# Small work of the middle blocks over more steps, later TensorE jobs behind VectorE's results, and most norms on GpSimd

### Which function is being tuned?

```python
x = x + xattn0(ctx, ctx, _layernorm(x))          # queries from x, keys and values from ctx, then @ Wo.T + bo
x = x + ffn0(_layernorm(x))
x = x + xattn1(_layernorm(x), ctx, ctx, mask)    # masked softmax, biases on q, k, v
x = x + ffn1(_layernorm(x))

def ffn0(x):                                     # s_len is 4 and there are 16 heads, so each head
    cap = s_len // n_head                        # takes cap = 0 tokens and outs is zero
    ...
    y = t + outs
    return layernorm(y) * ln_g + ln_b

def ffn1(x):
    h = bit_linear(x, w1)                        # x rounded to 8 bits by its row's max, w1 to -1, 0, 1
    h = depthwise_conv1d(h.transpose(0, 2, 1), conv_w, conv_b).transpose(0, 2, 1)   # three taps along the sequence
    return bit_linear(silu(h), w2)               # the same rounding again
```

### Which lines change?

1. A table `FFN` gives the steps of the layer 1 feed-forward part for each block. For block 3 it now runs from 7.5 to 31 steps after the block's end instead of 7 to 18, for block 5 from 7 to 23 instead of 7 to 18. Blocks 6 and 7 keep their steps. In blocks 3 and 5 `back_x` comes after `round_x`, and `spread_scale` after `xq_t` by half a step or more.
2. The task `silu` is parted: ScalarE's tanh is now `tanh`, and VectorE's product stays `silu`, each with a step of its own.
3. A table `CHAIN` gives the steps from a block's end through output projection, normalisations and the next layer's query. After block 0 they are as before, with `proj_q` at 14 and `read_q` at 17. After blocks 1, 2 and 4 `proj_q` goes from 14 to 16.5, `write_q` from 15 to 17.5 and `read_q` from 17 to 19.5 (block 4's chain feeds block 7). The tasks between come up to 2 steps later.
4. In layer 0 the `norm`, `x_t`, `proj_q` and `read_q` of blocks 2 and 4 themselves come one to two steps later.
5. All norms except three of the 20 (`DVE_NORMS`) are done by GpSimd, with the same instructions, in a helper `normalise`.

```diff
+CHAIN = {
+    0: (1, 1.5, 3, 4, 5, 6, 8, 9, 11, 12, 13, 14),
+    1: (1, 2, 4, 5.5, 6, 7.5, 8, 9.5, 11.5, 13, 15, 16.5),
+    3: (1, 1.5, 3, 4, 5, 6) + 6 * (0,),
+}
+
+
...
+def ffn_steps(max_x, xq, up, tap, conv, tanh, silu, hid, max_h, scale, round_1, hq, down):
+
+    return ([("max_x", 0, max_x)] + xq + [("up", t, s) for t, s in enumerate(up)] + [("tap", t, s) for t, s in enumerate(tap)]
+            + [("conv", c, s) for c, s in enumerate(conv)] + [("tanh", t, s) for t, s in enumerate(tanh)]
+            + [("silu", t, s) for t, s in enumerate(silu)] + [("hid_t", t, s) for t, s in enumerate(hid)]
+            + [("max_h", t, s) for t, s in enumerate(max_h)] + [("scale_h", 0, scale), ("round_h", 0, scale), ("round_h", 1, round_1)]
+            + [("hq_t", t, s) for t, s in enumerate(hq)] + [("down", 0, down), ("store", 0, down + 0.5)])
+
+
+def near(late):
+
+    return ffn_steps(7, [("round_x", 0, 7.5), ("spread_scale", 0, 8), ("xq_t", 0, 8.5)], (9.5, 10), (10, 10.5),
+                     (10.5, 11, 11.5, 12), (12, 13), (12, 13), (14 + late, 14.5 + late), (14.5 + late, 15 + late),
+                     15.5 + 1.5 * late, 16 + 1.5 * late, (16.5 + 1.5 * late, 17 + 1.5 * late), 29.5 if late else 18)
+
+
...
+FFN = {
+    3: ffn_steps(7.5, [("round_x", 0, 8.5), ("back_x", 0, 9.5), ("xq_t", 0, 10.5), ("spread_scale", 0, 11)], (12.5, 13.5), (14.5, 15.5),
+                 (15, 16, 17, 18), (18.5, 20.5), (19.5, 21.5), (24, 25), (25, 26), 26.5, 28, (29, 29.5), 31),
+    5: ffn_steps(7, [("round_x", 0, 8), ("back_x", 0, 8.5), ("xq_t", 0, 10), ("spread_scale", 0, 10.5)], (11.5, 12), (12.5, 13),
+                 (12.5, 13.5, 14, 15), (14.5, 16), (15.5, 16.5), (18, 18.5), (18.5, 19), 19.5, 20.5, (21.5, 22), 23),
+    NB - 2: near(4),
+    NB - 1: near(0),
+}
 
...
-            add(s + (1 if k > 1 else 0.5), "norm", k, 0)
+            add(s + (2 if k > 1 else 0.5), "norm", k, 0)
         add(s + 2, "proj_k", k, 1)
         add(s + 2, "split_k", k, 1)
         if layer == 0:
-            add(s + 2.5, "x_t", k, 0)
+            add(s + (4 if k > 1 else 2.5), "x_t", k, 0)
         add(s + 3, "write_k" if k >= EXPANDED else "move_k", k, 0)
         if layer == 0:
-            add(s + 3.5, "proj_q", k, 0)
-            add(s + 3.5, "split_q", k, 0)
-            add(s + 4, "write_q" if k >= EXPANDED else "move_q", k, 0)
+            q = s + (5.5 if k > 1 else 3.5)
+            add(q, "proj_q", k, 0)
+            add(q, "split_q", k, 0)
+            add(q + 0.5, "write_q" if k >= EXPANDED else "move_q", k, 0)
             add(s + 4 if k > 1 else -5 + k, "add_bo", k, 0)
...
-                add(max(s + 7, free) if k > 1 else -4, "read_q", k, 0)
+                add(max(s + 9, free) if k > 1 else -4, "read_q", k, 0)
         e = PER_BLOCK * (k + 1)
-        add(e + 1, "out_t", k, 0)
-        add(e + 1.5, "out_t", k, 1)
-        add(e + 3, "heads_t", k, 0)
-        add(e + 4, "proj_o", k, 0)
-        add(e + 5, "stats", k, 1)
-        add(e + 6, "norm", k, 1)
+        steps = CHAIN[3 if layer else 0 if k == 0 else 1]
+        (out0, out1, heads, proj, stats1, norm1, stats2, norm2, stats_q, norm_q, x_q, proj_q) = [e + n for n in steps]
...
-            add(e + 8, "stats", k, 2)
-            add(e + 9, "norm", k, 2)
-            add(e + 11, "stats", k1, 0)
-            add(e + 12, "norm", k1, 0)
-            add(e + 13, "x_t", k1, 0)
-            add(e + 14, "proj_q", k1, 0)
-            add(e + 14, "split_q", k1, 0)
-            add(e + 14, "add_bo", k1, 0)
-            add(e + 15, "write_q", k1, 0)
-            add(max(e + 17, free), "read_q", k1, 0)
+            add(stats2, "stats", k, 2)
+            add(norm2, "norm", k, 2)
+            add(stats_q, "stats", k1, 0)
+            add(norm_q, "norm", k1, 0)
+            add(x_q, "x_t", k1, 0)
+            add(proj_q, "proj_q", k1, 0)
+            add(proj_q, "split_q", k1, 0)
+            add(proj_q, "add_bo", k1, 0)
+            add(proj_q + 1, "write_q", k1, 0)
+            add(max(proj_q + 3, free), "read_q", k1, 0)
         else:
...
+            for name, t, step in FFN[k]:
+                add(e + step, name, k, t)
+                if name == "max_x" and k >= NB - 2:
+                    add(e + step, "back_x", k, 0)
...
+DVE_NORMS = (("norm", 0, 0), ("norm", 1, 0), ("norm", NB - 1, 1))
...
+        def normalise(eng, unit, task):
+
+            kind, k, t = task
+            layer, b = BLOCKS[k]
+            dst, m = norm_target(k, t), NTH[task] % NM
+            src = z if (layer == 0 and t == 2) else res[:, b, :, :]
+            eng.wait_ge(rstd_done, NTH[task] + 1)
+            if t == 0:
+                before = [q for q in JOB if q[0] == "x_t" and BLOCKS[q[1]][0] == layer and NTH[q] < NTH[("x_t", k, 0)]]
+                if before:
+                    eng.wait_ge(filled, JOB[before[-1]] + 1)
+            if layer == 0 and t == 1 and b:
+                eng.wait_ge(ffn0_added, b)
+            for i in range(QT):
+                ins = unit.tensor_scalar(dst[:, i, :], src[:, i, :], moments[m][:, i, 0:1], rstd[m][:, i:i + 1],
+                                              ALU.subtract, ALU.mult)
+            ins.then_inc(norm_done, 1)
...
-                    elif kind == "norm" and t == 2:
+                    elif kind == "norm" and task not in DVE_NORMS:
+                        normalise(pool, nc.gpsimd, task)
+                        if t < 2:
+                            continue
...
-                    elif kind == "silu":
+                    elif kind == "tanh":
...
-                    elif kind == "norm":
-                        layer, b = BLOCKS[k]
-                        dst, m = norm_target(k, t), NTH[task] % NM
-                        src = z if (layer == 0 and t == 2) else res[:, b, :, :]
-                        dve.wait_ge(rstd_done, NTH[task] + 1)
-                        if t == 0:
-                            before = [q for q in JOB if q[0] == "x_t" and BLOCKS[q[1]][0] == layer and NTH[q] < NTH[("x_t", k, 0)]]
-                            if before:
-                                dve.wait_ge(filled, JOB[before[-1]] + 1)
-                        if layer == 0 and t == 1 and b:
-                            dve.wait_ge(ffn0_added, b)
-                        for i in range(QT):
-                            ins = nc.vector.tensor_scalar(dst[:, i, :], src[:, i, :], moments[m][:, i, 0:1], rstd[m][:, i:i + 1],
-                                                          ALU.subtract, ALU.mult)
-                        ins.then_inc(norm_done, 1)
+                    elif kind == "norm" and task in DVE_NORMS:
+                        normalise(dve, nc.vector, task)
```

More of the change, by code:

```diff
@@ L85, in schedule @@
             if layer == 0:
-                add(max(s + 7, free) if k > 1 else -4, "read_q", k, 0)
+                add(max(s + 9, free) if k > 1 else -4, "read_q", k, 0)
         e = PER_BLOCK * (k + 1)
-        add(e + 1, "out_t", k, 0)
-        add(e + 1.5, "out_t", k, 1)
-        add(e + 3, "heads_t", k, 0)
-        add(e + 4, "proj_o", k, 0)
-        add(e + 5, "stats", k, 1)
-        add(e + 6, "norm", k, 1)
+        steps = CHAIN[3 if layer else 0 if k == 0 else 1]
+        (out0, out1, heads, proj, stats1, norm1, stats2, norm2, stats_q, norm_q, x_q, proj_q) = [e + n for n in steps]
+        add(out0, "out_t", k, 0)
+        add(out1, "out_t", k, 1)
+        add(heads, "heads_t", k, 0)
+        add(proj, "proj_o", k, 0)
+        add(stats1, "stats", k, 1)
+        add(norm1, "norm", k, 1)
         if layer == 0:
@@ L97, in schedule @@
             free = PER_BLOCK * (old + 1) if old is not None else -99
-            add(e + 8, "stats", k, 2)
-            add(e + 9, "norm", k, 2)
-            add(e + 11, "stats", k1, 0)
-            add(e + 12, "norm", k1, 0)
-            add(e + 13, "x_t", k1, 0)
-            add(e + 14, "proj_q", k1, 0)
-            add(e + 14, "split_q", k1, 0)
-            add(e + 14, "add_bo", k1, 0)
-            add(e + 15, "write_q", k1, 0)
-            add(max(e + 17, free), "read_q", k1, 0)
-        else:
[L109 to L138, removed]
```

### What did one profiled run look like?

How to read it: one execution, slowest core, us unless ns; L and a number is a source line. 1 busy time by engine, 2 the same in 40 slices (tenths; PEclk the granted TensorE clock), 3 DMA queues, 4 the chain that set the end, 5 groups by cost and what they waited for, 6 DMA issues and landing times.

```text
span 333.9 us, 14761 instructions
## 1 busy us (share of the span) xinstructions
PE 272.4 (82%) x6274; PEld 186.9 (56%) x6274; DVE 255.9 (77%) x683; ACT 218.1 (65%) x457; POOL 102.0 (31%) x220
## 2 busy tenths in 40 slices
PE   3229899889998989999888689999999689877432
PEld 1103367566665657797656366797776366544221
DVE  5218999999987887877797977878789986463773
ACT  3004398669787876867686756867667685795453
POOL 6837836005433942452150100453110100100100
PEclk9999799999999999999999979999999999999755
DMA  4625895600621473043307100043300000000000
GB/s 131 162 74 163 172 283 175 116 4 20 168 76 36 145 148 99 5 124 72 102 2 177 17 2 21 4 140 56 99 4 3 3 2 20 4 2 3 2 16 18
DMA packets 20375, 23.98 MB, mean 72 GB/s; under 512 B 2358, under 2 KB 17622, under 8 KB 19542
## 3 DMA queue, kind: packets, MB, share of 16 engines
q1 hardware_dynamic: 19484, 22.31, 25.9%
q10 hardware_dynamic: 826, 0.72, 0.8%
HBM read 13.44 MB, written 9.37 MB: 68 GB/s over the span
## 4 chain that ended last, share of the span: by engine, by line
PE 57%; DVE 17%; issue 7%; ACT 6%; POOL 5%; DMA 5%; ACTq 1%; SPq 0%; DVEq 0%; POOLq 0%
PE st L874 18%; PE pv L928 14%; PE sm L874 11%; PE side L874 10%; DVE masked L708 4%; DMA qst<-q_scratch 3%; DVE row_max L705 2%; ACT probs L580 2%; PE side L1017 2%; DVE y L836 1%; ACTq L356 1%; ACT o_raw L587 1%; DMA q_scratch<-q_parts 1%; DMA ctx_sb<-ctxT 1%; DVE y L843 1%
## 5 line engine op out<-in xcount | busy, mean ns | idle before, releaser
L580 ACT ACTIVATE probs<-st 128x512 f32<-128x512 f32 x256 | 149.0, 595 | 50.7 <-PE st L874 48.6
L874 PE MATMUL sm<-kst,qst 128*32 128x512 bf16 x1024 | 113.5, 392 | 19.6 <-DMA qst<-q_scratch 13.3
L874 PE MATMUL st<-qst,kst 128*32 128x256 bf16 x2048 | 113.0, 275 | 0.8 <-ACT probs L580 0.8
L708 DVE CUSTOM_DVE_ANT_0 masked<-sm,mask_max 128x512 bf16<-128x512 f32 x128 | 85.5, 686 | 21.0 <-PE sm L874 19.9
L705 DVE TENSOR_REDUCE row_max<-sm 128x1 f32<-128x512 f32 x128 | 82.2, 684 | 23.4 <-PE sm L874 21.8
L874 PEld LDWEIGHTS st<-qst,kst 128*32 128x32 bf16 x2048 | 69.7, 97 | 31.8 <-ACT probs L580 4.1
L928 PE MATMUL pv<-probs,vst 128*32 128x256 f32 x1024 | 84.1, 384 | 2.5 <-ACT o_raw L587 2.0
L874 PE MATMUL st<-mask_exp,id 128*32 128x512 bf16 x512 | 56.8, 380 | 1.8 <-ACT probs L580 1.8
L874 PEld LDWEIGHTS sm<-kst,qst 128*32 128x32 bf16 x1024 | 37.9, 98 | 28.3 <-DMA qst<-q_scratch 14.1
L928 PEld LDWEIGHTS pv<-probs,vst 128*32 128x32 f32 x1024 | 35.1, 110 | 13.9 <-ACT o_raw L587 6.6
L547 POOL CAST max_parts<-row_max 128x8 bf16<-128x8 f32 x32 | 6.5, 202 | 106.5 <-DVE row_max L708 81.9
(11 more groups left out here) (121 smaller groups left out, 344.7 us busy)
## 6 DMA issues: line engine op xcount, KB each, us to landing
kst<-k_scratch SPq DMA_DIRECT2D x14, 384.0 KB, 5.9
k_scratch<-k_parts SPq DMA_DIRECT2D x7, 384.0 KB, 2.9
qst<-q_scratch SPq DMA_DIRECT2D x14, 192.0 KB, 6.2
k_scratch<-k_parts SPq DMA_DIRECT2D x7, 256.0 KB, 2.9
q_scratch<-q_parts SPq DMA_DIRECT2D x7, 192.0 KB
k_scratch<-k_parts SPq DMA_DIRECT2D x10, 128.0 KB, 3.0
q_scratch<-q_parts SPq DMA_DIRECT2D x7, 128.0 KB
ctx_sb<-ctxT SPq DMA_DIRECT2D x2, 256.0 KB, 3.0
```

What stands on the lines that cost most here:

```text
L580: nc.scalar.activation(probs[step % NP][:, 2 * odd:2 * odd + 2, :], st[half % NST][:, :, :], ACT.Exp, scale=SCALES[layer]).then_inc(exp_do ...
L708: nc.vector.tensor_tensor_reduce(masked[:, n % 2, :], sm[count % NSM][:, :], mask_max[:, n // HG, :], 1.0, MASK_EXP, ALU.add, ALU.max, m_o ...
L874: ins = nc.tensor.matmul(out[c:c + 32], lhsT[:, c:c + 32], rhs, start=start, stop=stop)
```

### How fast was the old version?

| | |
|---|---|
| median of three runs (lowest, highest) | 335.72 us (332.91, 339.03) |
| the profiled execution's own time | 335.67 us |
| its span | 333.9 us |
| TensorE matmul busy | 272.4 us, 82% |
| VectorE busy | 255.9 us, 77% |
| ScalarE busy | 218.1 us, 65% |
| GpSimd busy | 102.0 us, 31% |
| granted TensorE clock, mean | 0.957 |

### What did the forecast say?

The prediction took TensorE to bound the middle, with VectorE just as full in the squeezed feed-forward parts. It summed 335.7 - 7 - 1 + 4 = 331.7 us, between 325.5 and 338.5.

### Faster or slower?

New time over old: 1.031, so slower.

The changed kernel takes 346.55 us (344.54 to 347.99) against 336.46 us (332.91 to 339.38) for the kernel before: a ratio of 1.031, interval 1.027 to 1.036. The profiled execution took 345.72 us, its span is 342.9 us.

What follows compares the result with a forecast made beforehand.

Steps and rivals of the forecast that it cites:

- the price of the norms on GpSimd: Norms leaving VectorE gain 1 us elsewhere; slower norms on GpSimd, in order with its splits, may add to the wait.
- the squeezed feed-forward parts: Behind blocks 3 and 5, the wider schedule and norms leaving VectorE bring back 7 of TensorE's 12.3 us idle.
- the query of block 7: Projected 2.5 steps later, its load lands at about 246.8 us, and all score work waits some 4 us.
- The strongest way to the other side: GpSimd's norms take twice VectorE's time, queries of blocks 3 and 7 land over 5 us late, giving 338 us.

### Why was the prediction wrong?

The prediction was 331.7 us, between 325.5 and 338.5; measured were 346.55 us. The main cause of the outcome: 17 norms on GpSimd and two loads that came too late cost 6%, and the spread feed-forward steps give back 3%. With the feed-forward steps alone the kernel took 326.98 us (ratio 0.971); the whole change took 346.55 us (1.031). With all norms put back on VectorE the whole change took 337.52 us (1.001), and with the two late loads put right as well 325.59 us (0.966). The step that failed is the price of the norms on GpSimd, put at a gain of 1 us where it was a cost of 3%; beside it, a second late load was missed.

**Right in direction, too small in size: the squeezed feed-forward parts.** The prediction said that TensorE is idle for 12.3 us where the feed-forward parts of blocks 3 and 5 are squeezed in, that spreading brings 7 us of it back, and 1 us comes from norms elsewhere. The feed-forward steps alone made the kernel 2.9% faster, about 10 us. From step 69 to 121 it took 112.10 us in place of 122.37, with 2594 matmuls in both. TensorE's idle time there fell from 13.8 to 5.6 us, so 8.2 us came back where 7 was taken; and its busy time fell by 2.0 us, for which the prediction had no term. The idle time was not the whole loss: behind one of the pauses TensorE worked at a lower granted clock. The kernel before, in three windows of 4 us inside that stretch (TensorE's busy time and matmuls come first after the length, the granted clock is the third number from the end):

```profile
188.00:192.00 4.00, 1.74 (x32) 0.72 (x32) 3.96 (x11) 2.15 (x5) 0.23 (x1) 1.00 0.00 0
192.00:196.00 4.00, 3.73 (x37) 2.11 (x41) 2.54 (x8) 1.35 (x3) 0.00 (x0) 0.60 0.02 4
196.00:200.00 4.00, 3.46 (x78) 2.85 (x69) 3.25 (x11) 3.19 (x6) 0.39 (x2) 0.98 0.00 1
```

TensorE is busy for 1.74 of 4 us, and then for 3.73 of 4 at 0.60 of the full clock, with 37 matmuls where the next window holds 78. With the feed-forward steps spread the stretch runs at 1.00.

**Right: the query of block 7.** The prediction said that its load lands late because its projection comes 2.5 steps later, and that all score work waits some 4 us. Steps 97 to 101 took 12.99 us against 9.01, with one wait of 3.7 us for that load. With the old chain steps, and the norms still on GpSimd, they took 8.97.

**Wrong: norms on GpSimd as a gain.** The prediction gave this part 1 us of gain, and named slower norms on GpSimd only as something that may add to a late load. Put back on VectorE, they make the changed kernel 3% faster; alone in the kernel before they cost 6.2% (357.15 us). It took VectorE's time of 342 ns for an instruction and looked at VectorE's relief, not at GpSimd's price: 802 ns for the same instruction, so 1.6 us for a norm, and that in series with others. The relief came as it said (VectorE's busy time fell from 255.9 to 244.7 us), but did not pay for that. Between blocks 0 and 3 three norms, gamma, beta and the addition run on GpSimd one behind the other, with VectorE's `stats` between them. GpSimd's timeline in the kernel after:

```profile
86.21 1.59 POOL L363 TENSOR_SCALAR z<-z,moments,rstd 128x128 f32<-128x128 f32 x2
...
89.51 0.73 POOL L593 TENSOR_TENSOR res<-res,z 128x256 f32<-128x256 f32 x1
...
92.28 1.58 POOL L363 TENSOR_SCALAR xq<-res,moments,rstd 128x128 f32<-128x128 f32 x2
```

VectorE's timeline in the same stretch:

```profile
90.28 0.49 DVE L758 BATCH_NORM_STATS2 bn<-res 128x6 f32<-128x128 f32 x2 [1.93 <-POOL res L593]
```

VectorE, in order, waits 1.93 us for `res`, the score banks fill up behind it, and TensorE waits 1.75 us for a row maximum and then 1.94 us for `xq`, as its timeline in the kernel after shows:

```profile
91.68 0.40 PE L893 MATMUL sm<-kst,qst 128*32 128x512 bf16 x4 [1.75 <-DVE row_max L737]
...
94.01 0.41 PE L985 MATMUL side<-id,xq 128*128 128x128 f32 x2 [1.94 <-POOL xq L363]
```

Steps 29 to 33 took 11.82 us against 7.13, and 7.14 with the norms back. Of the 4.7 us, 1.9 are TensorE's busy time, which went from 6.35 to 8.26 us for the same 144 matmuls while the granted clock was 0.86 in place of 1.00. The Trainium skill says in "GPSIMD Engine Reference", section 4.1, that a two-input elementwise operation is about 2 times slower on GpSimd and a one-input operation is roughly at line rate. Here the norm, with one tensor input and two scalars per partition, took 1.6 to 2.3 times VectorE's mean time, depending on the tile (492 ns for `z` from `res`, 342 for `xq`, against 799 and 802), so the trace doesn't bear out the line rate for it.

**Missed altogether: the load of the row maxima at step 48.** The prediction looked at the sync engine for one load, block 7's query. The same later steps put the write of block 4's query, with its waits for GpSimd's split, at the moment when the keys of block 4 and the row maxima of step 48 stand behind it on that engine. The maxima were issued at 130.59 us and landed 6.47 us later, and steps 45 to 49 took 15.36 us against 8.40. The later write is the main part of it: with the norms on VectorE the stretch was still 13.82 us, and with only that write moved behind the two loads it took 9.35 us and the kernel 341.09 us (1.013). The norms have a share too: with them on GpSimd and the old steps the stretch took 12.87 us, with waits for `xq` and a row maximum in place of the load. The Trainium skill says in "DMA: Bandwidth & Descriptors", section "Queues, rings and completion order", that within one queue each DMA engine consumes descriptors in ring order. The trace fits that: the 4 KB went out 0.86 us after a load of 768 KB on the same queue, and the DMA engines' share was 1.01 from 132 to 137 us, when it landed. More loads were issued behind it in that time. No experiment put the small load ahead of the large one, so how much of the 6.47 us is the large load's stays open.

**The strongest way to the other side** that the prediction named was in part right. It said that norms take GpSimd twice VectorE's time, that the queries of blocks 3 and 7 both land late by more than 5 us, and that this gives 338 us. The norms were that slow, and block 7's load was waited for 3.7 us. But TensorE waited only 1.2 us for the load of block 3's query, against 1.1 us before; the loss ahead of it came from waiting for the norm's own result and for VectorE behind it. And 338 us lies below the 346.55 us measured, since it held neither the missed load nor the clock.

**An expectation on the way**, that the loss at steps 45 to 49 would vanish once the norms were back on VectorE, was wrong too. With the norms back the total of 337.5 us nearly fitted the 335 us expected, and only the split by steps showed that this stretch had kept 5.4 of its 7.0 us.

### What carries over to other kernels?

Before work is moved to another engine, price it by that engine's own rows, and follow the longest serial chain that it joins, not its busy share: GpSimd was 31% busy before and 38% after, and yet became the one that others waited for. When a task is put later in a list that engines go through in order, look at what stands behind its waits on every such engine, the one that issues DMAs above all: a load of 4 KB behind a wait and a large load held up the whole score work. Measure step by step between the same event of two traces; totals hide a gain of 10 us beside losses of 16.

### What was not expected of the hardware?

A pause of TensorE can be paid twice, once as idle time and once as a lower granted clock behind it. Windows of the kernel after, around the wait for the row maxima (TensorE's busy time and matmuls first after the length, third from the end the granted clock, then the DMA engines' share):

```profile
132.00:137.00 5.00, 0.98 (x10) 0.35 (x10) 0.54 (x2) 0.38 (x1) 0.27 (x1) 0.91 1.01 167
137.00:141.00 4.00, 3.90 (x48) 1.91 (x52) 1.40 (x4) 1.19 (x2) 0.39 (x2) 0.50 0.07 18
141.00:145.00 4.00, 4.00 (x100) 2.53 (x96) 1.86 (x6) 2.25 (x6) 1.07 (x2) 0.76 0.09 24
```

After 5 us with 0.98 us of work TensorE ran for 4 us at a granted clock of 0.50, that is 1.2 GHz of 2.4, with 48 matmuls where the next 4 us, at 0.76, hold 100. The wait was 3.7 us long, and the stretch of four steps lost 7.0 us, of which 2.3 are busy time (9.51 us against 7.22, with fewer matmuls). The other long wait, of 3.7 us for block 7's query, came without it: the windows behind it show 1.00, and that stretch lost 4.0 us. With the norms back on VectorE the wait for block 7's query, 3.8 us there, was followed by 6 us at 0.72, and the stretch lost 5.1. So waits of 3.7 to 3.8 us came with and without a fall of the clock behind them, and the runs don't show what decides it.
